# The residual stream on 128 partitions, and its addition as one VectorE operation from PSUM

**Trace summary.** One profiled execution on the slowest core, in us unless ns is written; L12 is line 12 of the kernel. 1 busy time (PEld: TensorE's weight loads), 2 busy tenths in 40 slices (PEclk: granted clock), 3 DMA queues, 4 the chain that ended last, 5 costly groups with the idle time before them and its releaser, 6 DMA issues. The chain is left out here.

```text
span 4456.2 us, 41406 instructions
## 1 busy us (share of the span) xinstructions
PE 3790.4 (85%) x9552; PEld 1432.0 (32%) x9552; DVE 3905.1 (88%) x2854; ACT 2378.0 (53%) x2820; POOL 3268.5 (73%) x1794
## 2 busy tenths in 40 slices
PE   3999999987688888888888888888888888886888
PEld 1333333332233333333333333333333333332222
DVE  3999999993599999999999999999999999996655
ACT  2334433323566565666565665655666655563655
POOL 3888888883488888888888888888888888884000
PEclk8999999996799999999999999999999999998999
DMA  4454445542344444444444444444444444442332
GB/s 134 163 167 160 167 162 170 171 153 58 102 155 160 154 156 158 154 160 158 154 155 157 152 162 156 159 150 161 151 161 156 158 153 157 155 154 99 116 130 91
DMA packets 235046, 663.02 MB, mean 149 GB/s; under 512 B 53136, under 2 KB 71312, under 8 KB 234864
## 3 DMA queue, kind: packets, MB, share of 16 engines
q1 hardware_dynamic: 234992, 662.39, 44.6%
HBM read 620.69 MB, written 22.74 MB: 144 GB/s over the span
## 5 line engine op out<-in xcount | busy, mean ns | idle before, releaser
L573 POOL TENSOR_TENSOR prod<-hst,c_sb 128x1024 f32<-128x1024 f32 x1024 | 2407.6, 2355 | 636.2 <-DVE hst L1344 377.6
L1344 DVE TENSOR_TENSOR_SCAN hst<-dA,psum 128x1024 f32<-128x1024 f32 x1024 | 2340.6, 2286 | 89.1 <-DVE psum L1333 27.9
L1049 PE MATMUL psum<-prod,ident 128*128 128x512 f32 x4096 | 1988.7, 609 | 3.2 <-POOL prod L573 3.1
L1333 DVE TENSOR_TENSOR psum<-dtu,psum 128x1024 f32<-128x1024 f32 x1024 | 1240.5, 1211 | 112.8 <-PE psum L1039 112.6
L1049 PEld LDWEIGHTS psum<-prod,ident 128*128 128x128 f32 x4096 | 793.4, 195 | 676.2 <-issue 525.4
L721 ACT ACTIVATE dA<-dt,wpost 128x1024 f32<-128x1024 f32 x768 | 872.8, 1143 | 181.6 <-DVE hst L1344 171.5
L1039 PE MATMUL psum<-bcp,select 128*128 128x512 bf16 x2048 | 629.8, 390 | 307.9 <-DVE hst L1344 282.0
L1076 PE MATMUL psum<-xin,wpre 128*128 128x512 f32 (+1 forms) x960 | 519.2, 651 | 165.9 <-POOL xin L583 135.0
L1039 PEld LDWEIGHTS psum<-bcp,select 128*128 128x128 bf16 x2048 | 146.6, 98 | 1076.1 <-DVE hst L1344 837.2
L767 ACT ACTIVATE raw<-psum 128x512 f32<-128x512 f32 x128 | 76.3, 596 | 644.9 <-PE psum L1076 644.1
L1076 PEld LDWEIGHTS psum<-xin,wpre 128*128 128x128 f32 (+1 forms) x960 | 179.0, 201 | 478.0 <-issue 440.1
(11 more groups left out here) (155 smaller groups left out, 2680.7 us busy)
## 6 DMA issues: line engine op xcount, KB each, us to landing
c_sb<-bc_rows SPq DMA_DIRECT2D x1024, 512.0 KB, 3.7
gbc<-gate_rows SPq DMA_DIRECT2D x64, 512.0 KB, 7.3
xin<-xin SPq DMA_DIRECT2D x64, 255.8 KB, 2.9
wpre<-wall_dram_m SPq DMA_DIRECT2D x48, 322.0 KB, 4.8
bc_rows<-rows SPq DMA_DIRECT2D x64, 128.0 KB, 3.9
wpre<-wall_dram_m SPq DMA_DIRECT2D x16, 386.0 KB, 4.2
b_parts<-b_parts SPq DMA_DIRECT2D x64, 96.0 KB, 3.7
bcp<-b_parts SPq DMA_DIRECT2D x64, 96.0 KB, 3.2
```

The costliest lines, as they stand in the source:

```text
L573: nc.gpsimd.tensor_tensor(prod[g_par(s)][:], hst[s % 4][:], c_sb[s % 4][:], ALU.mult).then_inc(ph.prod, 1)
L1049: i = nc.tensor.matmul(ypsum[:, h, :], ident[:], prod[g_par(s)][:, h * HL:(h + 1) * HL], start=(s == 0), stop=(s == NS - 1))
L1333: nc.vector.tensor_tensor(bbc_flat[g_par(s)], dtu[q.par][:], bbc_flat[g_par(s)], ALU.mult).then_inc(ph.dbu, 1)
L1344: nc.vector.tensor_tensor_scan(hst[s % 4][:], dA[s % 4 if m1_kind else q.par][:], bbc_flat[g_par(s)], 0.0, ALU.mult, ALU.add).then_inc(ph. ...
```

**Timings so far.**

- time of the profiled execution: 4457.95 us
- its span: 4456.2 us
- TensorE matmul busy: 3790.4 us (85%)
- VectorE busy: 3905.1 us (88%)
- ScalarE busy: 2378.0 us (53%)
- GpSimd busy: 3268.5 us (73%)
- mean granted TensorE clock: 0.95 of full speed

**Computes.**

```python
residual = hidden + residual
hidden = residual * rsqrt(mean(residual ** 2, -1) + EPS) * norm_w   # 64 channels
u, z = split(hidden @ in_w)                                         # 128 channels each
u = silu(depthwise_conv4(u) + cb)
dt_r, Bm, Cm = split(u @ xp_w);  dt = softplus(dt_r @ dt_w + dt_b)
def step(h, t):                                                     # 16 states for each channel
    h = exp(dt_t[..., None] * A) * h + (dt_t * u_t)[..., None] * B_t[:, None, :]
    return h, einsum('bds,bs->bd', h, C_t)
hidden = ((y + u * D) * silu(z)) @ out_w
```

**Modification.** R becomes [128, 4096]: the two halves of an image's tokens lie on the two halves of the partitions. Element-wise work on R, its square and its scale goes from 64x1024 to 128x512. The mean is one matmul with a block-diagonal matrix instead of two; it moves from slots 11 and 12 to slot 4, and its Ln and Exp on ScalarE from slots 12 and 13 to 5 and 6. The scaled block goes into a staging tile in slot 7 of GpSimd instead of slot 15, and four DMAs issued in slot 13 lay it out for the projections, instead of one DMA that made the shifted copy. The two matmuls of the z projection use different halves of the contraction rows and two banks (pbank and qbank), and the other projections alternate between the banks. The two matmuls of the output projection write the two partition halves of one bank. ScalarE's two copies out of PSUM (L856) and GpSimd's addition (L627, L630) are gone; VectorE adds from PSUM into R in slot 10 (Mamba-1), or multiplies from PSUM into R in slot 12 (Mamba-2), and waits for its own write before it counts the semaphore up. The stage between the phases and the last stage take R in the new layout.

```diff
-        R = sb("R", [C, TOK])
+        R = sb("R", [P, B * HL])
         ident = sb("ident", [P, P])
         select = sb("select", [P, NS, P], BF16)
-        mean_c = sb("mean_c", [P, P])
+        mean_c = sb("mean_c", [P, C])
+        mean_bd = sb("mean_bd", [P, P])
...
-            def shift(ph, m):
-
-                sp.wait_ge(ph.xp, m.n + 1)
-                sp.dma_start(xp[m.par][C:P, 5:4 + L], xp[m.par][0:C, 4:3 + L]).then_inc((ph.shift0, ph.shift1)[m.par], 16)
+            def block_rows(ph, m):
+
+                sem = (ph.shift0, ph.shift1)[m.par]
+                if ph.kind == "m1":
+                    sp.wait_ge(ph.xp, m.n + 1)
+                    src = stage
+                else:
+                    sp.wait_ge(ph.res, m.n + 1)
+                    src = image_of(R, m)
+                wait(sp, ph.pre_mm, ph.pre_uses * ((m + -2).n + 1))
+                carry_wait(sp, passed)
+                for h in range(2):
+                    for g in range(2):
+                        o = 4 + g + h * HL
+                        sp.dma_start(xp[m.par][g * C:(g + 1) * C, o:o + HL], src[h * C:(h + 1) * C, :]).then_inc(sem, 16)
...
+                        if s == 13 and left > 1:
+                            block_rows(ph, q + 2)
...
                 def block_in(m):
 
-                    wait(pool, ph.pre_mm, ph.pre_uses * ((m + -2).n + 1))
-                    dst = xp[m.par][0:C, 4:4 + L]
-                    src = R[:, bass.ds(m.image * L, L)]
-                    pool.wait_ge(ph.res, m.n + 1)
-                    if ph.kind == "m1":
-                        pool.wait_ge(ph.rstd, m.n + 1)
-                        nc.gpsimd.tensor_tensor(dst, src, rstd, ALU.mult).then_inc(ph.xp, 1)
-                    else:
-                        carry_wait(pool, passed)
-                        nc.gpsimd.tensor_copy(dst, src).then_inc(ph.xp, 1)
+                    pool.wait_ge(ph.rstd, m.n + 1)
+                    before = m + -1
+                    wait(pool, (ph.shift0, ph.shift1)[1 - m.par], 64 * (before.half + 1))
+                    nc.gpsimd.tensor_tensor(stage[:], image_of(R, m), rstd[:], ALU.mult).then_inc(ph.xp, 1)
...
-                def residual(m):
-
-                    r = R[:, bass.ds(m.image * L, L)]
-                    pool.wait_ge(ph.post_ev, UPDATED_OF[ph.kind] + ph.post_uses * (m.n + 1))
-                    if ph.kind == "m1":
-                        nc.gpsimd.tensor_tensor(r, r, projd[:], ALU.add).then_inc(ph.res, 1)
-                    else:
-                        pool.wait_ge(ph.grs, m.n + 1)
-                        nc.gpsimd.tensor_tensor(r, projd[:], rstd, ALU.mult).then_inc(ph.res, 1)
...
-                in_slot = 15 if ph.kind == "m1" else 6
-                res_slot = 13 if ph.kind == "m1" else 15
+                m1_kind = ph.kind == "m1"
+                in_slot = 7
...
-                def scale_out(m, s):
-
-                    if s in (12, 13):
-                        h = s - 12
-                        if h == 0:
-                            wait(act, ph.xp, m.n)
-                        act.wait_ge(ph.pre_mm, U * m.n + h + 1)
-                        nc.scalar.activation(rstd[:, h * HL:(h + 1) * HL], pbank[0:C, :], ACT.Ln, bias=eps_c[0:C, :]).then_inc(ph.pre_ev, 1)
-
                 def scale(m, s):
+
                     if s == 1:
-
                         act.wait_ge(ph.res, m.n + 1)
-                        wait(act, ph.pre_mm, U * (m.n - 1) + 2)
-                        nc.scalar.activation(tmp[0:C, :], R[:, bass.ds(m.image * L, L)], ACT.Square).then_inc(ph.sq, 1)
-                    if s == 13:
-                        act.wait_ge(ph.pre_ev, U * m.n + 2)
-                        nc.scalar.activation(rstd, rstd, ACT.Exp, scale=-0.5).then_inc(ph.rstd, 1)
+                        wait(act, ph.m_mm, m.n)
+                        nc.scalar.activation(tmp[:], image_of(R, m), ACT.Square).then_inc(ph.sq, 1)
+                    if s == 5:
+                        act.wait_ge(ph.m_mm, m.n + 1)
+                        wait(act, ph.xp, m.n)
+                        nc.scalar.activation(rstd[:], pbank, ACT.Ln, bias=eps_c).then_inc(ph.m_ev, 1)
+                    if s == 6:
+                        act.wait_ge(ph.m_ev, m.n + 1)
+                        nc.scalar.activation(rstd[:], rstd[:], ACT.Exp, scale=-0.5).then_inc(ph.rstd, 1)
...
-                def projected_out(m, s):
-
-                    h = s - out_at
-                    act.wait_ge(ph.post_mm, V * m.n + V - 1 + h)
-                    act.wait_ge(ph.res, B + m.n)
-                    nc.scalar.activation(projd[:, h * HL:(h + 1) * HL], pbank[0:C, :], ACT.Copy).then_inc(ph.post_ev, 1)
...
+                    def x_halves(o):
+
+                        proj(0, banks[m_first], [w[0:C, o:o + DI]], [x[0:C, 4:4 + HL]])
+                        proj(1, banks[1 - m_first], [w[C:P, o:o + DI]], [x[C:P, 5 + HL:5 + L]])
+
+                    if s == 0:
+                        pe.wait_ge((ph.wpre0, ph.wpre1)[m.par], 16 * (m.half + 1))
+                        pe.wait_ge((ph.shift0, ph.shift1)[m.par], 64 * (m.half + 1))
+                        wait(pe, ph.pre_ev, U * m.n)
+                        if post_before is not None:
+                            pe.wait_ge(ph.post_ev, post_before + up)
+                        if m1_kind:
+                            pe.wait_ge(ph.m_ev, 2 if post_before is None else m.n + 1)
+                        wait(pe, ph.poly, 4 * m.n)
+                        m_first = 0
+                        x_halves(W_Z)
...
+                def block_scale(m, pre_count):
+
+                    pe.wait_ge(ph.sq, m.n + 1)
+                    wait(pe, ph.pre_ev, pre_count)
+                    wait(pe, ph.m_ev, m.n)
+                    nc.tensor.matmul(pbank, mean_bd[:], tmp[:], start=True, stop=True).then_inc(ph.m_mm, 1)
+
+                out_slot = 9 if m1_kind else 11
...
+                    def pair_out(lhsT, rhs):
                         wait(pe, ph.pre_ev, pre_before)
-                        pe.wait_ge(ph.post_ev, up + V * m.n + use)
-
-                    if not m1_kind and s in (9, 10):
+                        for h in range(2):
+                            i = nc.tensor.matmul(pbank[h * C:(h + 1) * C, :], lhsT, rhs[:, h * HL:(h + 1) * HL], start=True, stop=True)
+                        i.then_inc(ph.post_mm, 1)
...
+                def residual(m):
+
+                    r = image_of(R, m)
+                    dve.wait_ge(ph.post_mm, V * (m.n + 1))
+                    if m1_kind:
+                        i = nc.vector.tensor_tensor(r, r, pbank, ALU.add)
+                    else:
+                        dve.wait_ge(ph.grs, m.n + 1)
+                        i = nc.vector.tensor_tensor(r, pbank, grstd[:], ALU.mult)
+                    i.then_inc(ph.post_ev, 1)
+                    dve.wait_ge(ph.post_ev, UPDATED_OF[ph.kind] + V * (m.n + 1))
+                    dve.sem_inc(ph.res, 1)
+
+                res_slot = 10 if m1_kind else 12
...
-                nc.gpsimd.tensor_tensor(R[:, b * L:(b + 1) * L], xc[b % 4][:], mrs[b % 2][:], ALU.mult).then_inc(mid_out, 1)
+                nc.gpsimd.tensor_tensor(R[:, b * HL:(b + 1) * HL], xc[b % 4][:], mrs[b % 2][:], ALU.mult).then_inc(mid_out, 1)
```

More of the change, by code:

```diff
@@ L163, in build @@
             small1 = sb("small1", [P, 3, N_M1], to=st)
[L164 to L167, removed]
+            pair = sb("pair", [P, P], to=st)
+            stats = sb("stats", [P, B, 1, 6], to=st)
+            mv = sb("mv", [P, B, 2], to=st)
+            gn = sb("gn", [P, 4, B], to=st)
             iota_u = sb("iota_u", [P, E], U32, to=st)
         with ExitStack() as st:
-            xp = [sb(f"xin{p}", [P, 4 + L], to=st) for p in range(2)]
+            xp = [sb(f"xin{p}", [P, 5 + L], to=st) for p in range(2)]
             us = [sb(f"us{p}", [P, 2, L], to=st) for p in range(2)]
@@ L183, in build @@
             rows = sb("rows", [P, L], to=st)
-            rstd, bcx = rows[0:C, :], rows[C:C + 2 * NS, :]
-            tmp = sb("tmp", [P, L], to=st)
+            bcx = rows[C:C + 2 * NS, :]
+            rstd = sb("rstd", [P, HL], to=st)
+            grstd = sb("grstd", [P, HL], to=st)
+            stage = sb("stage", [P, HL], to=st)
+            tmp = sb("tmp", [P, HL], to=st)
             y1 = sb("y1", [P, L], to=st)
             logs = sb("logs", [P, L], to=st)
-            projd = sb("projd", [C, L], to=st)
             b_cols = sb("b_cols", [P, P], to=st)
@@ L198, in build @@
         with ExitStack() as st:
[L199 to L202, removed]
+            x1 = [sb(f"x1img{p}", [P, HL], to=st) for p in range(4)]
+            xc = [sb(f"xc_{p}", [P, HL], to=st) for p in range(4)]
+            msq = [sb(f"msq_{p}", [P, HL], to=st) for p in range(2)]
+            mrs = [sb(f"mrs_{p}", [P, HL], to=st) for p in range(2)]
         with ExitStack() as st:
-            xa = [sb(f"xa{p}", [P, HL], to=st) for p in range(2)]
             x1t = [sb(f"x1t{p}", [P, HL], to=st) for p in range(2)]
```

(98 more changed lines are left out.)

178 lines of the change are left out of this document (73 added, 105 removed).

**After the run.** New time over old: 0.971, so faster.

The changed kernel took 4327.85 us (median of 4 runs, 4326.64 to 4333.34) against 4458.66 us for the kernel before (4453.94 to 4461.23) in the same comparison: a ratio of 0.971, 95% interval 0.9693 to 0.9727, or 131 us less. The profiled execution has a span of 4324.8 us.

A forecast was written before the change was run, and what follows sets the result against it. The prediction took VectorE to bound both scan phases and summed 56 - 90 - 6 - 10 - 7 = -57 us to 4402 us, 8 times in 10 between 4350 and 4445 us.

The forecast's parts named there:

- VectorE bounds both scan phases: Both scan phases: VectorE sets the time; in Mamba-1 TensorE holds it up about three times an item, about 1.9 us.
- The late block's stall goes, worth about 90 us: Mamba-1 phase: with GpSimd's scaled block written eight slots earlier, VectorE's stall goes nearly completely, 48 x 1.9 = about 90 us.
- The copies on ScalarE and the additions on GpSimd are off the path: Scan phases: the ScalarE copies and GpSimd additions that the change removes are off the path; no gain counted for them.
- The VectorE addition costs 56 us: Scan phases: one 128x512 VectorE operation from PSUM an item, 0.68 us plus 0.19 us wait, 64 x 0.87 = 56 us added.
- The Mamba-2 phase gives back some 6 us: Mamba-2 phase: VectorE busy 769.41 of 780 us, so little to win back, perhaps 6 us in all.
- The stage between the phases gives 10 us, ends and set-up 7 us: Between the phases: halving a chain of small ScalarE operations saves about 10 us; phase ends and set-up about 7 us.
- The way to the other side: decays or the output projection late by 1.5 us an item: Mamba-1 items: decays or output projection 1.5 us late would cancel the gain, about 4480 us; slower by over 0.2% given 0.10.

**Why the prediction was wrong.**

The main cause of the gain: GpSimd was late at the end of each Mamba-1 item, with 4.7 us of work on 64x1024 tiles (the scaled block, 2.34 us, and the residual addition, 2.36 us). TensorE, an in-order engine, stood idle for about 2.8 us an item, its granted clock then mostly fell to half, and through this VectorE lost 104 to 107 us over the phase. The changed kernel gives GpSimd one 128x512 operation of 1.27 us instead. A kernel that differed from the one before only in writing the block two slots sooner and in adding just 8 columns of the residual (its residual stream is thus not updated in the Mamba-1 phase) took 4351.69 us, with a Mamba-1 phase of 2799.6 us against 2903.8 us. The second cause is the stretch between the two phases, 146.2 to 88.1 us.

The part of TensorE's clock can be read from the kernel before. Its first matmuls on the late block, in four items that follow each other, and a row by stretch behind each of the first three starts (busy us of each engine, TensorE first; the third number from the end is the granted clock):

```profile
2504.10 2.06 PE L1076 MATMUL psum<-xin,wpre 64*128 64x512 f32 x2 [2.90 <-POOL xin L583]
...
2565.70 1.09 PE L1076 MATMUL psum<-xin,wpre 64*128 64x512 f32 x2 [2.83 <-POOL xin L583]
...
2624.46 1.12 PE L1076 MATMUL psum<-xin,wpre 64*128 64x512 f32 x2 [2.90 <-POOL xin L583]
...
2684.76 2.04 PE L1076 MATMUL psum<-xin,wpre 64*128 64x512 f32 x2 [2.81 <-POOL xin L583]
```

```profile
2504.00:2510.00 6.00, 5.90 (x8) 1.98 (x8) 4.64 (x3) 2.58 (x3) 2.06 (x1) 0.50 0.76 242
2566.00:2574.00 8.00, 8.00 (x20) 2.82 (x19) 7.72 (x5) 6.04 (x7) 5.37 (x3) 1.00 0.86 254
2626.00:2630.00 4.00, 4.00 (x7) 1.25 (x5) 3.77 (x3) 2.80 (x4) 0.92 (x2) 0.57 0.78 266
```

The block is about as late in each of them. Where the clock stayed at 2.4 GHz (the second item), VectorE's multiplies waited 0.25 us for TensorE and the next item's block came 58.8 us later; where it was at 1.2 GHz (the first), they waited 2.85 us and it took 61.6 us; where it fell only behind the first matmuls (the third), 1.67 and 60.3 us. This pattern runs through the whole phase: of the 46 items in which TensorE waited for the block, 11 were of the second kind, 11 of the third and 24 of the first. The mean distance is 60.6 us, 1.8 us above that of an item at full clock: some 90 of the 107 us, an estimate, went through the half clock and not through the lateness itself. No run here changed the clock alone. With GpSimd relieved the longest wait of TensorE from 1500 to 2490 us was 1.2 us, and the mean clock from 1200 to 3900 us was 1.00, against 0.96 before. In the changed kernel the clock still falls (0.50 from 2048 to 2050 us, behind waits of 3.10 and 2.41 us for VectorE), but in slots in which TensorE has little to do, and VectorE does not wait for it there.

- **VectorE bounds both scan phases.** Right: its busy time rose from 3905.1 to 3919.5 us while the kernel lost 131 us, all of it idle time.
- **The late block's stall goes, worth about 90 us.** It went: the Mamba-1 phase is 107 us shorter without it (2903.8 to 2796.5 us, each without an addition on VectorE). The size came from a list of waits, 1.9 us an item; an operation that is held up also loses its overlap with the one before. A multiply that does not wait starts 2.19 us after the scan before it (2001.30 to 2003.49 us); the one at 2022.43 us, listed with 1.16 us of idle time, starts 3.44 us after its scan, 1.25 us late. If each of the held-up multiplies, three an item on average, loses such 0.09 us more than is listed, that is 13 of the 17 us in 48 items, an estimate. The cause was named too narrowly: writing the block earlier without lightening GpSimd gave 17 us (4440.98 us), since the products behind it then came late. And what keeps TensorE late in the slots behind was put down to the convolutions: before these VectorE waits 0.26 us each time, while the longer waits, mostly 1.0 to 1.3 us, come with matmuls at half clock.
- **The copies on ScalarE and the additions on GpSimd are off the path.** Wrong as it stood for GpSimd's addition: on 64x1024 it took 2.36 us an item, and cutting it to 8 columns gave 89 us (4440.98 to 4351.69 us). On 128x512, at 1.27 us, it is off the path: put back there, with the ScalarE copy, it cost VectorE nothing that shows: from 1500 to 2490 us VectorE waited only for its own results, and the Mamba-1 phase took 2796.5 us.
- **The VectorE addition costs 56 us.** Right: with it put back on the other engines the two scan phases were 12.6 and 42.5 us shorter, 55 us, and the kernel took 4273.57 us. This part of the change, the one in its title, is a loss; the layout pays for it.
- **The Mamba-2 phase gives back some 6 us.** It gave nothing: 919.2 us before, 919.3 us in the kernel without the VectorE addition.
- **The stage between the phases gives 10 us, ends and set-up 7 us.** This is the step that failed most: these stretches gave 58.1 + 10.0 + 10.3 = 78 us, 61 us more than the 17 us forecast. The stage was read as a chain of small ScalarE operations, with ScalarE busy 28.84 of 80 us, but the same row had TensorE busy 63.33 us at a clock of 0.55. It was bound by TensorE at 1.2 GHz: with eight 64-row passes an image put back into the changed kernel the stage took 49.7 us (50.7 us before, 24.7 us after; the upper 64 rows were left out of the means), with eight 128-row passes 28.1 us. The head of the Mamba-1 phase, 25 us shorter, was not looked at. 10.2 us of it lie between the last step-size operation and the first multiply (14.4 to 4.2 us); 8.1 of these are an order of the DMA queue, shown by moving one issue in the kernel before. The rest I can only read from the two traces: from the end of the stage to the first z projection 22.9 and then 16.7 us; from there to the first step-size operation, work that goes to and fro between TensorE and ScalarE over one bank before and two after, 26.3 and then 18.6 us; among the step-size operations 0.9 us less. How much of that is the second bank was not tried. Of the 10.0 us at the start, 5.7 lie where that order of the DMA queue matters (9.5 to 3.7 us); the other 4.2 us, and the 10.3 us ahead of the last stage, were not taken apart.
- **The way to the other side: decays or the output projection late by 1.5 us an item.** It did not come: from 1500 to 2490 us the changed kernel's VectorE waited for its own results only, 13.6 us in all.

The terms add up: 107 - 55 + 78 + 1 = 131 us (the last from the final stage). Against the forecast of 57 us, 61 of the missing 74 us lie between and around the phases, 17 in the stall, 1 each in the addition and the last stage, and 6 us of the forecast did not come.

The Trainium skill, on the page "TensorE: Matmul & The Clock Gate", section "What's actually happening", has a busy TensorE at 2.4 GHz. The trace of the kernel before differs: TensorE was busy 51.99 of the 52 us from 1048 to 1100 us, and the granted clock was 0.50. Here the measurement decides.

**What to carry to other kernels.**

An engine with idle time over the whole kernel can still be late once in each round: look for the wait of an in-order engine just ahead of a stall, and add up all that the late engine does there, since moving one operation hands the lateness to the next. Read the granted clock right behind TensorE's wait as well: in the kernel before, a wait of 2.8 us cost VectorE 0.25 us an item where the clock stayed up and 2.85 us where it fell. Moving element-wise work from 64x1024 to 128x512 nearly halves it (GpSimd 2.34 to 1.27 us, ScalarE 1.04 to 0.63, VectorE 1.21 to 0.68); once it is that small, leave it on an engine with room instead of giving it to the one that bounds. Read a short stage between phases with its granted clock: a TensorE that is busy all through at half clock is the bound, whatever the chain beside it looks like.

**What the runs showed of the hardware.**

- TensorE stayed at 1.2 GHz through 52 us of back-to-back fp32 matmuls over 64 rows, and again through 56 us (54.25 us busy, clock 0.50) with eight 64-row passes an image put back into the changed kernel. With eight 128-row passes it was at 1.00 from 1050 to 1066 us, after a first stretch at half clock. Among full-row matmuls in the scan phase the 64-row ones did run at full speed (1.12 us for two instructions, 2.07 us at half clock), so the runs show this for unbroken 64-row work only.
- Behind TensorE's wait for the block, 2.4 to 2.9 us in each of 46 items of the kernel before, the granted clock was 0.50 in 35 items and 1.00 in 11, measured from 2 to 4 us after the first matmul. What decides between the two is open.
- The two z matmuls in different halves of the rows ran beside each other: four instructions in 1.13 us, where one 64-row matmul's two instructions took 1.12 us before. The two output matmuls, in different halves of the columns, took 1.08 us for four, against 1.07 us for two. The Trainium skill says so on the page "TensorEngine Tiling (Array Packing)", section "Key Properties": tiles work in parallel. The traces agree.
- GpSimd's time went by the elements along a partition, not by the partitions: 2.34 us for 64x1024 and 1.27 us for 128x512.
